# Attention and experts on eight cores: probabilities kept on chip, two heads by 128 queries a slot

## The chip, the cores and the metric

The kernel runs on the 8 cores of one Trainium2 chip. Every core runs the same program on its own 4 of 32 batches; nothing passes between cores. A core has TensorE (PE, matrix products), VectorE (DVE), ScalarE (ACT), GpSimd (POOL) and SyncE (SP, which here issues DMAs), each with a queue of its own that it works off in order; they meet by semaphores. The metric is the device time of the slowest core, in microseconds.

## The reference

One transformer layer on x of 32 x 256 x 128, in f32: attention with 16 heads of 8 dimensions and clipped relative positions for keys and values (offsets from -64 to 64), then a mixture of 8 experts with hidden width 256, of which each token's two best count.

```python
x = x + _L0_attn_ref(_layernorm(x, axis=-1), ...)
x = x + _L0_ffn_ref(_layernorm(x, axis=-1), ...)
# attention
dist = jnp.clip(idx[None, :] - idx[:, None], -R, R) + R
pe_k = rel_emb_k[dist]
pe_v = rel_emb_v[dist]
score = jnp.einsum('bhqd,bhkd->bhqk', q, k) + jnp.einsum('bhqd,qkd->bhqk', q, pe_k)
attn = jax.nn.softmax(score, axis=-1)
ctx = jnp.einsum('bhqk,bhkd->bhqd', attn, v) + jnp.einsum('bhqk,qkd->bhqd', attn, pe_v)
# experts: weights is zero but for the two best gates of a token
layer_mult = jax.nn.silu(layer_w0) * layer_w1
intermediate = jnp.einsum('blnh,nhe->blne', layer_mult, wo_kernel)
output = jnp.einsum('blne,bln->ble', intermediate, weights)
```

## The kernel before

The program is written out by hand, engine by engine: five blocks of code, each with a loop over the same numbered slots (98 slots and two more), and tables that say which step falls into which slot. A unit is 8 heads of one batch, so a core has 8 units. A slot with attention takes one head with all its 256 queries, as two chunks of 128 queries.

**Attention in a slot.** PE makes scores of q and k (`scores`, line 573, bank s_b or h_b), and in the slot's later part the relative logits of the same head number one unit ahead (`rel_logits`, line 557): products of q with a window of 192 key offsets. A logit row is indexed by offset, and it is needed by key, which is a shift by one per query. The shift is made in DRAM: DVE copies the logits to lrow (line 1094), SP stores four heads to lscr (`store_l`, line 322) and reads them back with a row pitch that is one element shorter, as bias (`load_bias`, line 334):

```python
            return bass.AP(lscr.tensor, (half * NC + c) * CST + P - 1, [[IST - 1, P], [PITCH, HU], [1, WIN]])
```

DVE adds bias to the scores and takes the row's maximum in one instruction (line 1145), ACT makes the exponentials (prob, line 955), PE transposes prob (`transposes`, line 583, four blocks of 128 x 128), ACT copies them to pT (line 930).

**Values by offset.** For the second term of ctx the probabilities must be indexed by offset again. SP stores prob to pscr (`store_p`, line 343) and reads the shifted band back as prel (`load_prel`, line 355); PE transposes the band (`band_transposes`, line 596, bank rt_b), ACT copies it to rT. Offsets beyond the band share one value row: POOL multiplies prob with a mask (far, line 457) and DVE sums it (tail). Once in four slots `context` multiplies pT with the values (line 613) and rT with the table ev (line 617), four heads side by side in four column groups of the array, into pv_b.

**Order on SP.** Every four slots SP issues, in this order, two stores of logits, two stores of prob, two loads of bias, two loads of prel. Each load first waits for its store to land, and holds up all that is queued behind it:

```python
                    if 1 <= lu < NU:
                        store_l(lu, half)
                    if 0 <= pu < NU:
                        store_p(pu, half)
                    if 1 <= lu < NU:
                        load_bias(lu, half)
                    if 0 <= pu < NU:
                        load_prel(pu, half)
```

**Batch chain.** Before and after a batch's attention stand its small steps: layer norm, transposes and projection of x, the split of q and k into two parts (hi and lo), `stack` into groups of 32 rows, values, then the context's transposes, output projection, second norm, gate. They share one bank, lx_b, and sit at half slots given by tables.

**Experts.** From slot 33 on a table (`FILL`) gives each slot 0 to 3 halves; an expert j has two halves of six products each (`hidden`, lines 641 to 643, banks h_b and others). ACT makes tanh of the first half (line 913), DVE the silu (line 1243) and the product with the second half (line 1250). Between these two POOL multiplies with the token's weight (line 496). For that PE spreads the weight over 128 rows (`spread`, line 656) and ACT copies it to `we`. `output` (line 669) then sums all 8 experts of a batch in one bank:

```python
                for m in range(NM):
                    last = mm(OB[:, 0:S], wo_sb[:, e, m, :], act_of[j % RING][:, S * m:S * m + S],
                              start=(e == 0 and m == 0), stop=(e == NE - 1 and m == NM - 1))
```

At a batch's end ACT copies the sum, PE transposes it (line 843) and DVE adds it to the residual.

**Order on PE in a slot:** scores, transposes of the head eight slots back, context, logits, batch chain, expert half (with the spread ahead of it and a due output behind), band transposes. Up to slot 33, in each fourth slot, two filler products of 512 columns stand there too (line 741, `BUSY`).

## Time and profile before

| | us |
|---|---|
| median of 3 runs (334.68 to 346.04) | 341.08 |
| the profiled execution | 339.35 |
| its span, slowest core (core 3) | 337.6 |
| span of the quickest core (core 1) | 321.3 |
| PE busy, share of the span | 88% |
| DVE, ACT, POOL busy | 53%, 48%, 27% |
| moved by DMA | 53.48 MB |

The span runs from the first to the last instruction of a core. The profile's page is of core 3; where rows of core 1 are shown, they are from the same execution.
### The profile page before, as it was taken

What the parts mean: (1) busy time and instruction counts of PE and PEld (TensorE: products, weight loads), DVE (VectorE), ACT (ScalarE), POOL (GpSimd) and SP (SyncE); (2) the same over time, 40 slices, a digit from 0 to 9 for tenths busy, and PEclk for the clock granted to TensorE, in tenths of its full rate; (3) what the DMA queues carried; (4) which work ended last, traced back from release to release, by engine and by line L of the source; (5) the groups of instructions that cost most, each with busy time, mean ns of one, the idle gap of its engine ahead of it and who ended that gap; (6) DMA issues with size and microseconds to landing.
All of it is one profiled execution on the core that took longest, in us unless ns stands there. A gap on an engine that the chain in (4) does not pass through costs nothing.

```text
span 337.6 us, 5886 instructions; the slowest of 8 cores (321.3 to 337.6 us)
## 1 busy us (share of the span) xinstructions
PE 295.6 (88%) x1939; PEld 218.8 (65%) x1939; DVE 180.3 (53%) x590; ACT 163.2 (48%) x383; POOL 92.0 (27%) x108
## 2 busy tenths in 40 slices
PE   5777824997999699869999999999999999979995
PEld 1355613664766466548677777777787787768884
DVE  1756722535336565632556675775667733276442
ACT  1324412556537446515366553666676755323331
POOL 3500190063020220100222151213424232344351
PEclk9755555589559978765599995999999999999999
DMA  7479989899969989796576583689783250000000
GB/s 179 118 215 224 223 211 238 194 295 234 219 173 148 232 171 275 163 222 152 149 195 186 159 253 91 178 174 248 209 217 119 62 157 17 0 3 0 13 5 16
DMA packets 77230, 53.48 MB, mean 158 GB/s; under 512 B 4480, under 2 KB 76416, under 8 KB 77200
## 3 DMA queue, kind: packets, MB, share of 16 engines
q1 hardware_dynamic: 77200, 53.11, 64.1%
q8 instruction: 16, 0.26, 0.3%
q14 instruction: 14, 0.11, 0.1%
HBM read 25.84 MB, written 27.26 MB: 157 GB/s over the span
## 4 chain that ended last, share of the span: by engine, by line
PE 56%; DMA 24%; SPq 6%; DVE 5%; issue 3%; POOL 2%; ACT 1%; POOLq 0%; DVEq 0%; ACTq 0%
DMA pscr<-prob 15%; PE pt_b L583 9%; PE o_b L669 7%; PE h_b L641 6%; DMA prel<-pscr 5%; PE s_b L573 4%; PE rt_b L596 4%; PE h_b L643 3%; PE h_b L642 3%; PE pv_b L613 3%; SPq L322 3%; PE lx_b L557 3%; DMA prob<-ek_win 2%; DMA bias<-lscr 2%; PE rt_b L656 2%
## 5 line engine op out<-in xcount | busy, mean ns | idle before, releaser
L496 POOL TENSOR_TENSOR ffn<-ffn,we 128x512 f32<-128x512 f32 x32 | 40.9, 1277 | 105.4 <-DVE ffn L1243 105.4
L955 ACT ACTIVATE prob<-sneg,nmax 128x256 f32<-128x256 f32 x128 | 57.4, 499 | 4.3 <-DVE nmax L1145 4.2
L1145 DVE CUSTOM_DVE_ANT_0 sneg<-s_b,bias 128x256 f32<-128x256 f32 x96 | 36.8, 421 | 35.5 <-PE s_b L573 23.5
L930 ACT ACTIVATE pT<-pt_b 128x512 f32<-128x512 f32 x64 | 38.0, 593 | 32.3 <-PE pv_b L617 24.0
L961 ACT ACTIVATE rT<-rt_b 128x256 f32<-128x256 f32 x64 | 24.6, 384 | 58.1 <-PE rt_b L596 57.5
L583 PE MATMUL pt_b<-small_sb,prob 128*128 128x128 f32 x256 | 48.5, 320 | 0.4 <-ACT pT L930 0.3
L596 PE MATMUL rt_b<-small_sb,prel 128*128 128x128 f32 x128 | 28.7, 310 | 18.4 <-DMA prel<-pscr 18.4
L457 POOL TENSOR_TENSOR far<-prob,small_sb 128x256 f32<-128x256 f32 x32 | 19.7, 638 | 75.8 <-ACT prob L955 75.8
L583 PEld LDWEIGHTS pt_b<-small_sb,prob 128*128 128x128 f32 x256 | 31.5, 158 | 9.8 <-issue 3.7
L641 PE MATMUL h_b<-xw_hi,w_hi 128*128 128x256 f32 x100 | 35.6, 356 | 0.0
L669 PE MATMUL o_b<-ffn,wo_sb 128*128 128x256 f32 x128 | 33.6, 387 | 0.2 <-DVE ffn L1250 0.2
L596 PEld LDWEIGHTS rt_b<-small_sb,prel 128*128 128x128 f32 x128 | 16.6, 154 | 23.2 <-issue 20.4
L642 PE MATMUL h_b<-xw_lo,w_hi 128*128 128x256 f32 x100 | 29.4, 294 | 0.0
L643 PE MATMUL h_b<-xw_hi,w_lo 128*128 128x256 f32 x100 | 29.3, 293 | 0.0
L573 PE MATMUL s_b<-qk 32*128 32x256 f32 x96 | 27.6, 373 | 1.3 <-DVE qk L1067 1.3
L1094 DVE COPY lrow<-o_b 128x384 f32<-128x384 f32 x33 | 18.3, 556 | 19.5 <-PE o_b L557 18.9
L1243 DVE SCALAR_TENSOR_TENSOR ffn<-ffn,h_b 128x512 f32<-128x512 f32 x26 | 17.7, 681 | 14.5 <-ACT ffn L913 14.5
L669 PEld LDWEIGHTS o_b<-ffn,wo_sb 128*128 128x128 f32 x128 | 22.5, 193 | 2.5 <-DVE ffn L1250 0.6
L641 PEld LDWEIGHTS h_b<-xw_hi,w_hi 128*128 128x128 f32 x100 | 20.0, 200 | 5.0 <-issue 1.3
L557 PE MATMUL o_b<-ek,qk 32*128 32x192 f32 x68 | 20.2, 388 | 3.4 <-DVE lrow L1094 3.3
L573 PEld LDWEIGHTS s_b<-qk 32*128 32x128 f32 x96 | 17.3, 223 | 8.9 <-issue 8.6
L613 PE MATMUL pv_b<-pT,val 128*32 128x256 f32 x256 | 21.5, 463 | 1.2 <-ACT rT L961 1.2
(195 smaller groups left out, 522.5 us busy)
## 6 DMA issues: line engine op xcount, KB each, us to landing
lscr<-lrow SPq DMA_DIRECT2D x32, 384.0 KB, 4.9
bias<-lscr SPq DMA_DIRECT2D x32, 384.0 KB, 5.7
pscr<-prob SPq DMA_DIRECT2D x32, 384.0 KB, 7.5
prel<-pscr SPq DMA_DIRECT2D x32, 256.0 KB, 4.4
ffn<-w SPq DMA_DIRECT2D x2, 1024.0 KB, 8.5
lscr<-pT SPq DMA_DIRECT2D x4, 256.0 KB, 6.1
resid<-x SPq DMA_DIRECT2D x4, 128.0 KB, 6.3
out<-resid SPq DMA_DIRECT2D x4, 128.0 KB, 1.8
```

Of the source, the lines that this page charges most:

```text
L496: gp_.tensor_tensor(t_, t_, we[:, j % 2, :].unsqueeze(1).to_broadcast([P, NM, S]), ALU.mult).then_inc(s_agw, 1)
L573: last = mm(score_bank(slot)[:, S * c:S * c + S], qk[rows, b % 2, g, 0, P * c:P * c + P], qk[rows, b % 2, g, 1, :], start=True, stop=True)
L583: last = tr(PT[:, S * kc + P * c:S * kc + P * c + P], prob[:, v % 2, c, n, P * kc:P * kc + P], ident)
L596: last = tr(RT[:, P * c:P * c + P], prel[:, c, n, :], ident)
L613: mm(o_of(m), val[:, b % 2, kc, UH * half + HU * quad + m, :], pT[:, m, kc, :], start=(kc == 0), stop=False)
L641: mm(o_m, w01_hi[:, i, e, cols], xw_hi[:, b % 2, :], start=True, stop=False)
L642: mm(o_m, w01_hi[:, i, e, cols], xw_lo[:, b % 2, :], start=False, stop=False)
L643: last = mm(o_m, w01_lo[:, i, e, cols], xw_hi[:, b % 2, :], start=False, stop=True)
L669: last = mm(OB[:, 0:S], wo_sb[:, e, m, :], act_of[j % RING][:, S * m:S * m + S], start=(e == 0 and m == 0), stop=(e == NE - 1 and m == NM ...
L930: f(pT[:, hp, :, :], PT[:, :].rearrange("p (c s) -> p c s", c=NC), ACT.Copy).then_inc(s_pt, 1)
L955: f(prob[:, u % 2, c, n, :], sneg[:, n % 2, c, :], ACT.Exp, bias=nmax[:, n % 2, c:c + 1], scale=-1.0).then_inc(s_exp, 1)
L1145: V.tensor_tensor_reduce(out=sneg[:, n % 2, c, :], in0=score_bank(UH * u + n)[:, S * c:S * c + S], in1=bias[:, c, n, :], scale=-1.0, scala ...
```

## The change

- **Slots.** A slot takes two heads with 128 queries of one chunk; a window is 8 slots (16 heads, one chunk of one batch), a core has 8 windows. There are 92 slots; expert half h stands in slot 26 + h.
- **Scores and later logits alternate.** `scores_and_logits` issues score, logit, score, logit: the scores of slot s and the logits of slot s + 6 (`LEAD`). The two slots' heads lie in different groups of 32 rows of the array.
- **Logits** still go through lscr. SP stores two slots' logits in one DMA and loads their bias in one; `store_logits` and `load_bias` stand in odd slots. Copies to lrow are done by DVE in even slots and by ACT in odd ones.
- **Probabilities stay on chip.** pscr, prel, the band transposes, rT, far and tail are gone, and so are their DMAs. In their place a table evt holds, for groups of 8 queries, the value rows by key (constant along diagonals, so 24 blocks for each chunk serve all groups). It is made once from windows that SP reads from a small DRAM scratch vscr (1 MB) and POOL corrects (`value_rows`). `value_products` multiplies it with pT, 64 rows of output, two column groups side by side, into bank gx_b. Of each result only the block of a query's own row counts: DVE masks it (`own_rows`, 128 x 1024), and `context` sums it with a selector rsel, next to the products with the values.
- **Expert weights are applied to outputs.** `spread`, `we` and POOL's product are gone. `output` makes tokens by features for one expert, and `add_expert` on DVE multiplies with the token's weight and adds to the residual, so the last transposes go too.
- **Others.** No filler products after the start; constants of the start are made by DVE instead of POOL, and their loads are spread over SP and ACT; lo parts of a batch move from DVE to POOL.

The first place is PE with attention and experts together, one slot before. Names: pt_b<-small_sb,prob are the transposes, rt_b<-small_sb,prel the band transposes, h_b<-xw the expert half.

```order
L573 MATMUL s_b<-qk 128x256 x2
L583 MATMUL pt_b<-small_sb,prob 128x128 x4
L557 MATMUL lx_b<-ek,qk 128x192 x2
L641 MATMUL h_b<-xw_hi,w_hi 128x256
L642 MATMUL h_b<-xw_lo,w_hi 128x256
L643 MATMUL h_b<-xw_hi,w_lo 128x256
L641 MATMUL h_b<-xw_hi,w_hi 128x256
L642 MATMUL h_b<-xw_lo,w_hi 128x256
L643 MATMUL h_b<-xw_hi,w_lo 128x256
L596 MATMUL rt_b<-small_sb,prel 128x128 x2
```

The same place in a slot now:

```order
L503 MATMUL sa_b<-qk 128x256
L496 MATMUL rb_b<-ek,qk 128x192
L503 MATMUL sa_b<-qk 128x256
L496 MATMUL rb_b<-ek,qk 128x192
L601 MATMUL h_b<-xw_hi,w_hi 128x256
L602 MATMUL h_b<-xw_lo,w_hi 128x256
L603 MATMUL h_b<-xw_hi,w_lo 128x256
L601 MATMUL h_b<-xw_hi,w_hi 128x256
L602 MATMUL h_b<-xw_lo,w_hi 128x256
L603 MATMUL h_b<-xw_hi,w_lo 128x256
L543 MATMUL pt_b<-small_sb,prob 128x128 x4
```

Scores (sa_b or sb_b<-qk) and logits (rb_b<-ek,qk) alternate ahead of the expert half, the transposes stand behind it, and the band transposes are gone.

The second place is PE where probabilities meet values, before, once in four slots:

```order
L583 MATMUL pt_b<-small_sb,prob 128x128 x4
L613 MATMUL pv_b<-pT,val 32x256 x8
L617 MATMUL pv_b<-rT,ev 32x128 x8
L557 MATMUL lx_b<-ek,qk 128x192 x2
L641 MATMUL h_b<-xw_hi,w_hi 128x256
```

Now the value products (gx_b<-pT,evt) stand in two following slots of a window:

```order
L543 MATMUL pt_b<-small_sb,prob 128x128 x4
L560 MATMUL gx_b<-pT,evt 64x128 x8
L503 MATMUL sa_b<-qk 128x256
L496 MATMUL rb_b<-ek,qk 128x192
L503 MATMUL sa_b<-qk 128x256
L496 MATMUL rb_b<-ek,qk 128x192
L543 MATMUL pt_b<-small_sb,prob 128x128 x4
L560 MATMUL gx_b<-pT,evt 64x128 x16
```

and the rest in the next two, here the first of them:

```order
L543 MATMUL pt_b<-small_sb,prob 128x128 x4
L577 MATMUL gx_b<-pT,val 32x128 x8
L580 MATMUL gx_b<-mown,rsel 32x128 x4
L577 MATMUL gx_b<-pT,val 32x128 x8
L580 MATMUL gx_b<-mown,rsel 32x128 x4
```

The work of two contexts of four heads has become one stretch of four slots for all 16 heads, in one bank, gx_b.

The third place is SP around the load of the output weights (wo_sb), with a round of four slots before:

```order
L392 DMA wo_sb<-wo 128x16x128
L322 DMA lscr<-lrow 512x1x192 x2
L343 DMA pscr<-prob 512x1x192 x2
L334 DMA bias<-lscr 128x4x192 x2
L355 DMA prel<-pscr 128x4x128 x2
```

and a round of two slots ahead of that load and one behind it now:

```order
L292 DMA lscr<-lrow 512x1x192
L303 DMA bias<-lscr 128x4x192
L329 DMA wo_sb<-wo 128x16x128
L292 DMA lscr<-lrow 512x1x192
L303 DMA bias<-lscr 128x4x192
```

Two stores and two loads of probabilities are gone from each round, and each load of bias follows its own store directly.

```diff
-UH, HU = 8, 4
-UB = H // UH
-NU = NB * UB
+SL = 8
+NU = NB * NC
+NS = SL * NU
+LEAD = 6
...
-BUSY = (9, 0, 10, 0, 2)
...
+EV_AT = (9, 10)
+CTX_AT = (11, 12)
+LOAD_SLOT = (2, 9)
...
+FFN_SLOT = 26
+BUSY = (9, 10)
...
+SLOT_OF = {h: FFN_SLOT + h for h in range(2 * NJ)}
...
+    if c == 0:
+        return [(0, 15 - t)] + ([(1, 31 - t)] if t >= 8 else [])
+    return ([(0, 7 - t)] if t < 8 else []) + [(1, 23 - t)]
...
+            def store_logits(q):
+                c = q // 4 % 2
+                sp.wait_ge(s_ld, q + 1)
+                sp.wait_ge(s_la, q + 1)
+                if q >= 2:
+                    sp.wait_ge(s_br[(q - 2) % 4], 16 * ((q - 2) // 4 + 1))
+                col = (0, P)[c]
+                sp.dma_start(lscr[c, q % 2, :, :, col:col + WIN], lrow[:, q % 3, :, :]).then_inc(s_lw[q % 2], 16)
...
+            def load_bias(q):
+                c = q // 4 % 2
+                sp.wait_ge(s_lw[q % 2], 16 * (q // 2 + 1))
...
+                if q >= 4:
+                    sp.wait_ge(s_ttr, 4 * (q - 3))
+                sp.dma_start(bias[:, q % 4, :, R:R + WIN], by_key(c, q % 2)).then_inc(s_br[q % 4], 16)
...
-            def store_p(u, half):
...
-                    sp.dma_start(pscr[half, c, :, :, col:col + WIN],
-                                 prob[:, u % 2, c, heads, R * c:R * c + WIN]).then_inc(s_pw[half], 16)
...
-            def load_prel(u, half):
...
-                    sp.dma_start(prel[:, c, heads, :], by_offset(half, c)).then_inc(s_pr[half], 16)
...
+                x_ = slot + LEAD
+                if x_ % 2 == 1 and x_ < NS:
+                    store_logits(x_ // 2)
+                    load_bias(x_ // 2)
...
+            def value_rows(c):
...
+                gp_.tensor_tensor(evt[:, c, :, :].rearrange("p n (q d) -> p (n q) d", d=HD),
+                                  ev_raw[:, 64 * first:64 * (first + NEV)].rearrange("p (n d) -> p n d", d=HD),
+                                  edge[:, 1 - c, 0:HD].unsqueeze(1).to_broadcast([P, 8 * NEV, HD]),
+                                  ALU.subtract).then_inc(s_evt, 1)
...
+            def scores_and_logits(s):
...
+                x_ = s + LEAD
...
+                    if s >= 2:
...
+                    logits_taken(x_ - 1 if x_ > LEAD else LEAD - 2)
+                for i in range(2):
+                    if s < NS:
+                        last_s = scores(s, i)
+                    if x_ < NS:
...
-            def band_transposes(v, n):
...
-                    last = tr(RT[:, P * c:P * c + P], prel[:, c, n, :], ident)
...
+            def value_products(w, half):
...
+                pe.wait_ge(s_pt, SL * (w + 1))
...
+                for a in range(4):
+                    terms = [ev_terms(c, 2 * (4 * half + a) + par) for par in range(2)]
+                    for k in range(len(terms[0])):
+                        for par in range(2):
+                            t = 2 * (4 * half + a) + par
+                            kc, at = terms[par][k]
+                            last = mm(GX[64 * par:64 * par + 64, P * a:P * a + P], evt[:, c, at, :],
+                                      pT[:, w % 2, kc, :, 8 * t:8 * t + 8], start=(k == 0),
+                                      stop=(k == len(terms[0]) - 1))
...
+            def context(w, part):
...
+                    pe.wait_ge(s_m, 2 * w + 2)
...
+                for g in (2 * part, 2 * part + 1):
+                    for kc in range(NC):
+                        for m in range(4):
+                            mm(GX[32 * m:32 * m + 32, P * g:P * g + P], val[:, b % 2, kc, 4 * g + m, :],
+                               pT[:, w % 2, kc, 4 * g + m, :], start=(kc == 0), stop=False)
+                    for m in range(4):
+                        last = mm(GX[32 * m:32 * m + 32, P * g:P * g + P], rsel[:, :], mown[:, :, 4 * g + m, :],
...
-            def spread(j, heads):
...
+            def output(j):
...
-                mm(WB, pick[:, e, :], ws[:, b % 2, :], start=True, stop=True).then_inc(s_wb_ps, 1)
...
-                for m in range(NM):
-                    last = mm(OB[:, 0:S], wo_sb[:, e, m, :], act_of[j % RING][:, S * m:S * m + S],
-                              start=(e == 0 and m == 0), stop=(e == NE - 1 and m == NM - 1))
+                for c in range(NC):
+                    for m in range(NM):
+                        last = mm(OUTB[k][:, D * c:D * c + D], act_of[j % RING][:, S * m + P * c:S * m + P * c + P],
+                                  wo_sb[:, e, m, :], start=(m == 0), stop=(m == NM - 1))
...
+                scores_and_logits(slot)
+                for h in HALVES.get(slot, []):
+                    hidden(*divmod(h, 2))
...
+                if 1 <= slot <= NS:
+                    transposes(slot - 1)
...
+                if slot in EV:
+                    value_products(*EV[slot])
+                if slot in CTX:
+                    context(*CTX[slot])
+                for h in HALVES.get(slot, []):
+                    for k in WO_AFTER.get(h, []):
+                        output(k)
...
+            def own_rows(w, half):
+                dve.wait_ge(s_ev_ps, 2 * w + half + 1)
...
+                V.tensor_tensor(mown[:, 4 * half:4 * half + 4, :, :].rearrange("p a h (e q) -> p (a h) e q", e=2),
+                                GX[:, :].rearrange("p (k q) -> p k q", q=8).unsqueeze(2).to_broadcast([P, 64, 2, 8]),
+                                own[:, :, :].unsqueeze(1).to_broadcast([P, 64, 2, 8]),
+                                ALU.mult).then_inc(s_m, 1)
...
+            def add_expert(j):
...
+                o = OUTB[output_bank(j)]
+                dve.wait_ge(s_wo, j + 1)
...
+                for c in range(NC):
+                    V.scalar_tensor_tensor(resid[:, b, c, :], o[:, D * c:D * c + D], wf[:, b % 2, c, e:e + 1],
+                                           resid[:, b, c, :], ALU.mult, ALU.add).then_inc(s_add, 1)
```

## Rows read from the trace of the kernel before

**Rows 1.** Stretches of core 3: length, busy PE, PEld, DVE, ACT, POOL, clock, DMA share, GB/s.
```profile
26.00:55.00 29.00, 14.62 (x65) 10.72 (x66) 14.74 (x54) 9.18 (x20) 10.40 (x9) 0.50 0.95 219
55.00:152.00 97.00, 86.59 (x519) 57.65 (x519) 49.67 (x181) 49.66 (x117) 17.73 (x22) 0.75 0.95 213
152.00:287.00 135.00, 132.49 (x992) 103.70 (x992) 79.01 (x259) 81.50 (x198) 36.76 (x44) 0.91 0.60 160
287.00:337.60 50.60, 44.66 (x293) 37.08 (x293) 24.63 (x63) 16.31 (x37) 18.78 (x16) 0.99 0.02 6
```

**Rows 2.** The chain of waits of core 3, early: start, length, what.
```profile
2.65 6.38 DMA prob<-ek_win
...
22.37 0.40 SPq L334
...
22.81 6.32 DMA bias<-lscr
...
38.68 10.81 DMA pscr<-prob
```

**Rows 3.** DMA issues by tile: count, KB each, median us to landing.
```profile
lscr<-lrow SPq DMA_DIRECT2D x32, 384.0 KB, 4.9
...
pscr<-prob SPq DMA_DIRECT2D x32, 384.0 KB, 7.5
prel<-pscr SPq DMA_DIRECT2D x32, 256.0 KB, 4.4
```

**Rows 4.** Stretches of core 1, columns as in group 1.
```profile
63.00:66.00 3.00, 3.00 (x12) 2.00 (x10) 1.79 (x8) 1.77 (x4) 0.00 (x0) 0.50 0.93 264
72.00:75.00 3.00, 3.00 (x20) 2.16 (x19) 2.11 (x9) 2.63 (x8) 2.92 (x2) 1.00 1.12 208
146.00:271.00 125.00, 122.51 (x996) 96.23 (x997) 78.86 (x261) 81.79 (x199) 36.88 (x45) 1.00 0.75 170
```

**Rows 5.** PE of core 1 in order of time, attention alone.
```profile
101.15 0.79 PE L573 MATMUL h_b<-qk 32*128 32x256 f32 x2
101.87 1.11 PE L583 MATMUL pt_b<-small_sb,prob 128*128 128x128 f32 x4
```

**Rows 6.** PE of core 1 in order of time, attention and experts.
```profile
210.35 1.02 PE L669 MATMUL o_b<-ffn,wo_sb 128*128 128x256 f32 x4
211.21 0.38 PE L596 MATMUL rt_b<-small_sb,prel 128*128 128x128 f32 x2
211.52 0.50 PE L573 MATMUL s_b<-qk 32*128 32x256 f32 x2
211.95 0.65 PE L583 MATMUL pt_b<-small_sb,prob 128*128 128x128 f32 x4
212.53 1.07 PE L613 MATMUL pv_b<-pT,val 128*32 128x256 f32 x16
213.42 0.62 PE L617 MATMUL pv_b<-rT,ev 128*32 128x128 f32 x16
213.97 0.46 PE L557 MATMUL lx_b<-ek,qk 32*128 32x192 f32 x2
214.36 0.39 PE L641 MATMUL h_b<-xw_hi,w_hi 128*128 128x256 f32 x1
...
215.19 0.38 PE L596 MATMUL rt_b<-small_sb,prel 128*128 128x128 f32 x2
```

**Rows 7.** Stores of logits (line 322, core 3).
```profile
DMA to landing us min/median/max: 2.9/4.9/8.8
```

**Rows 8.** PE of core 3 at the start, in order of time.
```profile
14.79 0.36 PE L557 MATMUL s_b<-ek,qk 32*128 32x192 f32 x1
14.80 0.35 PE L557 MATMUL pt_b<-ek,qk 32*128 32x192 f32 x1
```

**Rows 9.** Groups by line and form, core 3: count, busy us, mean ns, idle before.
```profile
L1243 DVE SCALAR_TENSOR_TENSOR ffn<-ffn,h_b 128x512 f32<-128x512 f32 x26 | 17.7, 681 | 14.5 <-ACT ffn L913 14.5
...
L656 PE MATMUL rt_b<-ws,pick 16*128 16x256 f32 x32 | 12.6, 392 | 0.1
```

More of the change, by code:

```diff
@@ L43 @@
 PITCH = WIN + P
+BW = WIN + 2 * R
 VS = 32
@@ L768, in st_pre @@
-            def st_pre(hs):
+            pe.wait_ge(s_selc, 1)
+            stack(0, 0, H0)
+            stack(0, 1, H1)
+            pe.wait_ge(s_ek, 1)
+            pe.wait_ge(s_stk[0], 1)
+            pe.wait_ge(s_stk[1], 1)
+            for n, o in enumerate((RB, PT, SA, SB_)):
+                for i in range(2):
+                    last = rel_logits(n, i, o)
+                last.then_inc(s_l_ps, 1)
+            stack(0, 2, H0)
+            stack(0, 3, H1)
+            values(0)
+            pe.wait_ge(s_stk[2], 1)
@@ L769, in st_pre, with far_out, chain @@
+            def far_out():
+                free(lx_taken)
+                for c in range(NC):
+                    last = mm(LX[:, P * c:P * c + P], farT[:, c, :], wout_sb, start=True, stop=True)
+                last.then_inc(s_far_ps, 1)
+                lx_taken.append((s_bout, 1))
+            def chain(hs):
                 if hs in ROWS_T:
```

1190 lines of the change are left out of this document (459 added, 731 removed).

## The prediction

> **What bounds the kernel now.** I read the stretches of the slowest core first [rows 1]. They part the span into a start up to 26 us, attention alone until the first expert at 152 us (slot 33 of the loop), attention and experts together until 287 us (slot 71), and experts alone until 337.6 us. Two limits take turns. Up to 152 us it is the round trips through DRAM: the DMA engines are 95% busy and move 213 to 219 GB/s, and the chain shows what for. The first reduction waits for a bias load that lands at 29.1 us, and the first band transposes wait for the 10.81 us landing of a store of probabilities [rows 2]. In this stage four slots move three pairs of 384 KB (logits out and back, probabilities out) and one pair of 256 KB [rows 3]; at the rates of rows 1 that fills 13 us, over 3 us a slot. From 152 us on PE is busy 98% of the time: it sets the pace.
>
> PE's busy share hides a second thing. From 63 to 66 us and from 72 to 75 us PE is busy all the time, but the granted clock is 0.50 in the one and 1.00 in the other [rows 4], that is 1.2 and 2.4 GHz. In and before the first, PE had transposes and products of 32 rows, and two filler products of 512 columns; between the two it ran the first products of probabilities and values. Over the attention stage the clock averages 0.75 [rows 1], so the same instruction has two prices: four transposes take 1.11 us at the low level [rows 5] and 0.58 at the high one, from their start to the next [rows 6].
>
> **The change, term by term.** The profiled execution took 339.35 us, 1.75 more than its span and 0.5% less than the median of 341.08; I sum against it, for a slowest core. The number of slots with attention stays 64, and both kernels put about 38 of them beside experts (152 to 287 us before, slots 26 to 63 now), but attention alone falls from 33 slots to 26.
>
> *Start.* The key table stands second in its queue instead of fifth (it took 6.38 us from 2.65 [rows 2]), its three steps on POOL are gone, and the first load waits for one store instead of two. From 29.1 us I take off 4 for the table and 1.5 for the smaller first round: 23.5 us, between 20 and 29.
>
> *Slots 0 to 8.* Gone are stores and reloads of probabilities. New in the same queue are a 1 MB read of value windows and half a megabyte of zero margins, beside 1 MB of expert weights and about 3.5 MB of logits pairs: 6 MB at 219 GB/s [rows 1] is 27.5 us. This is DMA's term, and PE's 1.8 us a slot (below, without value products) hides in it.
>
> *Slots 9 to 25.* SP now does a serial loop for each two slots: store 384 KB, wait for the landing, issue the load. A store lands in 2.9 to 8.8 us, median 4.9 [rows 7], and the issue of the load takes 0.40 [rows 2]: 5.3 us for two slots at the median, 2.65 each. The bias has five slots of lead, so its own flight is covered while slots take over 2 us. PE must be compared with it. At 2.4 GHz eight slots cost 8 x (0.46 for scores with logits + 0.58 for transposes) + 6.6 for the two kinds of value products = 14.9 us, 1.9 a slot; at 1.2 GHz 8 x (0.72 + 1.11) [rows 5] + 13.2 = 27.8, 3.5 a slot. Four of each eight slots now hold products over all 128 rows, so I expect the clock to be up most of the time, and no worse than the 0.75 of today. I take 2.75 a slot, 47 us, and 4 more for the two further megabytes of expert weights (9 us at 219 GB/s, half of it hidden): 51.
>
> *Slots 26 to 63.* PE prices at 2.4 GHz [rows 6]: scores 0.43, transposes 0.58, logits 0.39, one half of an expert 0.83, band transposes 0.31, an output 0.86, the values of four heads 0.89, their band part 0.55. Eight slots before: 8 x 2.54 + 4 x 0.86 + 2 x 1.44 = 26.6 us without the spreads. Core 1 needed 125 us for the 38 slots of this stage at clock 1.00 [rows 4]; less the missing scores and logits of the last slots, that leaves about 1.25 us in eight for the small products of the batch chain.
> What goes: band transposes, spreads, and logits as a time of their own, since scores and logits now stand in different row groups and alternate. Such products start together: at 14.79 and 14.80 us two that follow each other begin 10 ns apart [rows 8]. So 0.82 becomes about 0.46, between 0.43 and 0.82.
> What comes: 24 value products of 64 rows of output in eight slots, each in two records. The nearest row is the band part, 16 records of 128 columns in 0.55 us with four side by side, 34 ns each; with two side by side 69 ns, so 48 records take 3.3 us, between 1.65 and 5.1 (the output's four records of 256 columns in 0.86 are 107 ns per 128 columns, one after the other). Values and selectors: 96 records at 34 ns, 3.3 us against 2.9. The output keeps its columns, 0.86.
> Now eight slots take 8 x (0.46 + 0.58 + 0.83) + 3.4 + 3.3 + 3.3 + 1.25 = 26.3, 3.3 a slot. With a little for in-order waits 3.4: 129 us. The gain here is small, because the value products eat what the transposes leave.
> DVE gains and loses about alike: half the logits copies and the tails leave it, 64 scaled additions and 16 spreads of the value products come. One of these has 1,024 columns; 512 columns take 0.68 us [rows 9], so 1.36, and PE's second half waits for it one slot later, when it has 1.4 us or more of other work.
>
> On the drain between shapes the rows come first: the two scores stream 256 columns each, for which the steps of 0.12 us between an expert's products at the same clock would make 0.24, and they take 0.43. The Trainium skill, "TensorEngine Tiling (Array Packing)", section Key Properties, says that a change of the tiling mode, not of the tile alone, drains TensorE. The trace agrees with about 0.2 us. By that rule the two value shapes add four changes in eight slots, 0.8 us, and stages two and three would take some 6 us more; the logits that no longer stand alone give it back.
>
> *Slots 64 to the end.* Today 50.6 us for 25 halves [rows 1]. Thirteen spreads of up to 0.39 us go [rows 9], 5 us; the value products of the last eight slots now fall here, 6.6; POOL's weighting and the last transposes, which stand between the last expert and the end, give back about 1.3: 51. The last batch's chain of small steps must be done ten slots after its last probabilities, with the experts of the third batch as cover.
>
> Sum: 23.5 + 27.5 + 51 + 129 + 51 + 1.75 = 283.75, and I say **283 us**. Before, the first two stages ended at 152 us and now at 102: this is nearly the whole gain.
>
> **Rivals.** *Faster, 254 us.* Stores land at their least, 2.9 us, so the loop costs 3.3 for two slots and PE at 2.4 GHz sets the early stage: 21 + 22 + 17 x 2.3 + 38 x 3.2 + 48 + 1.75. For it: the queue carries half of today's bytes. Against: only the quickest of 32 stores did so. The Trainium skill, "DMA: Bandwidth & Descriptors", section Anatomy of one DMA, has 2.0 us fixed and bytes at 436 GB/s for a transfer issued from GpSimd; by that an estimate for 384 KB is 2.9 us. The trace agrees with the least landing, not with the median.
> *The low clock stays, 310 us.* The filler products are gone, and PE idles more. Slots 9 to 25 at 3.5 instead of 2.75 are 13 us; if the value products also run one after the other, 1.8 us in eight slots add 14. For it: 0.50 over a fully busy PE [rows 4].
> *In-order queues, 306 us.* In even slots DVE reduces, copies logits and then waits for the tanh, which ACT starts after two exponentials; the next reduction stands behind that, and PE's scores behind the reduction. At 4.0 a slot instead of 3.4 this costs 38 x 0.6 = 23 us.
> *Slower, 382 us.* The logits still go through DRAM, and SP serves one store at a time. If each lands as late as the stores of probabilities do today, 7.5 us in the median [rows 3] and 10.81 in the chain, the middle is 9.15, a loop 9.55, and 32 loops take 306 us: with 23.5 + 51 + 1.75 it is 382. It decides the sign from 7.9 us a landing. Against: those stores share the queue with 2.9 MB in four slots, the new ones with 1.6.
>
> **How the numbers follow.** 283 has a chance of 0.5, with its own range of 270 to 298 from the bounds of start, pairing and overlap; 254 has 0.15, 310 has 0.2, 306 has 0.1 and 382 has 0.05. The range for 8 in 10 is 255 to 313. A difference of 2% is about what a measurement of this kernel can tell. All cases but the last are faster by more than that; I leave 0.03 for landings near the deciding point.
>
> **What would show it.** Right: the first expert at 98 to 106 us; DMA share near 0.6 in the attention stage; stores that land in 4 to 5 us, with SP waiting for them; scores and logits of a slot starting within 0.1 us; 3.2 to 3.5 us a slot beside experts, with PE over 95% busy. Wrong: a reduction that waits for bias loads beside experts, value products at over 5 us in eight slots, DVE or ACT as the last releaser of PE there, or a clock of 0.5 after slot 12.

## The result, and the profile after

The changed kernel takes 304.5 us (median of 10 runs, 302.8 to 307.5) against 341.4 before (10 runs): a ratio of 0.897, 95% interval 0.891 to 0.903. Predicted were 283 us with a range of 255 to 313. So the sign and the place of the gain were as forecast, and the gain is 37 us instead of 58; the time lies in the stated range, but outside the 270 to 298 us that the prediction gave its own case. (Executions in which the cores of one die ran at a lower clock are left out of the times of the experiments below, two of four for e9_pipe_lo.)

The profiled execution took 303.11 us; its slowest core is core 6. The first view gives its stretches, cut at the first reduction, near the first value products, at the first expert (117 us, slot 26) and behind the last scores (columns as in rows 1).

```profile
0.00:26.30 26.30, 14.24 (x61) 7.43 (x61) 9.03 (x25) 5.26 (x9) 5.26 (x12) 0.71 0.48 122
26.30:59.00 32.70, 20.86 (x94) 15.43 (x96) 13.22 (x55) 16.84 (x37) 18.09 (x23) 0.55 0.69 183
59.00:117.00 58.00, 44.84 (x478) 35.26 (x478) 27.28 (x99) 30.97 (x67) 11.94 (x15) 0.77 0.58 161
117.00:254.00 137.00, 129.84 (x1459) 109.81 (x1456) 98.10 (x340) 78.52 (x169) 6.26 (x10) 0.99 0.36 103
254.00:301.30 47.30, 40.82 (x426) 38.29 (x426) 31.83 (x82) 10.18 (x19) 1.65 (x3) 1.00 0.02 7
```

Beside [rows 1]: attention alone shrank from 126 us (26 to 152) to 91 (26.3 to 117), the 38 slots beside experts took 135 and take 137, the end took 50.6 and takes 47. Nearly all that the change brought lies in the stage without experts, as predicted; that stage is still 12 us longer than the 78.5 (27.5 and 51) of the prediction. DMA's share there is 0.58 to 0.69 where it was 0.95, so the bytes no longer fill it.

What fills it shows in the chain of waits of core 6 from 62 us on (start, length, what). Every piece of it for 36 us is a store of logits on its way, SP's issue of a load, and the next store:

```profile
62.85 5.22 DMA lscr<-lrow
...
69.11 9.00 DMA lscr<-lrow
...
78.60 4.63 DMA lscr<-lrow
...
84.73 8.33 DMA lscr<-lrow
...
93.54 5.58 DMA lscr<-lrow
```

The second and the fourth were issued right behind a megabyte of expert weights (w1 at 68.51, wo at 83.82). The rest take about 5 us. Not every core has this chain: from 62 to 111 us transfers make 61 to 76% of it on cores 1, 5, 6 and 7, 21% on core 0, and nothing on cores 2, 3 and 4, where products of PE stand in it instead. The two bounds lie close together. Over the whole run landings go from 2.9 to 10.5 us with a median of 4.2, beside 2.9 to 8.8 and 4.9 in [rows 7] (DMA issues by tile: KB each, median us to landing; beside [rows 3]):

```profile
lscr<-lrow SPq DMA_DIRECT2D x32, 384.0 KB, 4.2
bias<-lscr SPq DMA_DIRECT2D x32, 384.0 KB, 3.6
ffn<-w SPq DMA_DIRECT2D x2, 1024.0 KB, 7.9
...
pT<-vscr SPq DMA_DIRECT2D x1, 1024.0 KB, 10.3
```

Earlier, behind slot 6, the chain runs through a queue that I had not thought of. POOL makes the value table from the megabyte of value windows, and the low parts of batch 1, which the change moved from DVE to POOL, stand behind that; PE's stack waits 9.5 us for them:

```profile
44.23 3.15 POOL evt L377
47.38 1.35 POOL resid L371 x2
48.73 1.22 POOL qk_lo L366
49.96 0.14 issue
50.09 0.55 PE lx_b L477
```

Beside experts PE is the bound. Its instructions in order of time, full clock (beside [rows 6]); the two value-product groups (L560), and a slot's scores (L503) and logits (L496), which start together:

```profile
204.88 1.97 PE L560 MATMUL gx_b<-pT,evt 128*64 128x128 f32 x32
206.78 0.38 PE L503 MATMUL sa_b<-qk 32*128 32x256 f32 x1
206.78 0.46 PE L496 MATMUL rb_b<-ek,qk 32*128 32x192 f32 x2
207.00 0.28 PE L503 MATMUL sa_b<-qk 32*128 32x256 f32 x1
207.21 0.39 PE L601 MATMUL h_b<-xw_hi,w_hi 128*128 128x256 f32 x1
...
208.02 0.60 PE L543 MATMUL pt_b<-small_sb,prob 128*128 128x128 f32 x4
208.55 1.09 PE L560 MATMUL gx_b<-pT,evt 128*64 128x128 f32 x16
209.57 1.16 PE L616 MATMUL lx_b<-wo_sb,ffn 128*128 128x128 f32 x8
210.66 0.38 PE L503 MATMUL sb_b<-qk 32*128 32x256 f32 x1
```

And what PE waits for there (core 6, 117 to 254 us: total, times, longest); four lines with the same releaser, the scaled addition of an expert's output, make 4.9 of the 7 us that PE stands, and these are the longest:

```profile
PE lx_b L685 <- DVE resid L1019: 2.4, 5, 0.5
PE lx_b L456 <- DVE resid L1019: 1.5, 1, 1.5
```

### The profile page after: what moved, and what is told of

It reads as the page before. It is cut to its first block, busy times and chain, and to the rows that moved or that the text cites. A ratio compares the mean times of both kernels' runs of the same rounds, so it can differ in the third digit from the quotient of the medians.

```text
span 301.3 us, 6770 instructions; the slowest of 8 cores (294.5 to 301.3 us)
## 1 busy us (share of the span) xinstructions
PE 250.6 (83%) x2513; PEld 206.2 (68%) x2513; DVE 179.5 (60%) x599; ACT 141.8 (47%) x299; POOL 43.2 (14%) x63
## 4 chain that ended last, share of the span: by engine, by line
PE 53%; DMA 18%; DVE 11%; issue 9%; ACT 3%; POOL 3%; SPq 1%; DVEq 0%; ACTq 0%; POOLq 0%
DMA lscr<-lrow 13%; PE gx_b L560 7%; PE pt_b L543 6%; PE gx_b L577 4%; PE h_b L601 4%; PE lx_b L616 4%; PE gx_b L616 3%; DVE sneg L920 3%; PE h_b L603 3%; PE h_b L602 3%; PE sb_b L503 2%; DVE resid L1019 2%; PE sa_b L503 2%; PE gx_b L580 2%; DMA mown<-ek_win 2%
## 5 line engine op out<-in xcount | busy, mean ns | idle before, releaser
L920 DVE CUSTOM_DVE_ANT_0 sneg<-sa_b,bias 128x256 f32<-128x256 f32 x64 | 24.5, 420 | 34.9 <-issue 19.0
L789 ACT ACTIVATE pT<-pt_b 128x512 f32<-128x512 f32 x64 | 37.5, 586 | 10.5 <-PE pt_b L543 10.4
L920 DVE CUSTOM_DVE_ANT_0 sneg<-sb_b,bias 128x256 f32<-128x256 f32 x64 | 24.5, 421 | 21.9 <-PE sb_b L503 21.9
L496 PE MATMUL rb_b<-ek,qk 32*128 32x192 f32 x120 | 32.0, 351 | 0.9 <-DVE qk L892 0.9
L503 PE MATMUL sb_b<-qk 32*128 32x256 f32 x64 | 17.8, 362 | 15.8 <-DVE lrow L908 15.8
L931 DVE TENSOR_TENSOR mown<-gx_b,own 128x1024 f32<-128x1024 f32 x16 | 19.6, 1223 | 16.5 <-PE gx_b L560 16.5
L560 PE MATMUL gx_b<-pT,evt 128*64 128x128 f32 x384 | 28.0, 302 | 1.1 <-DVE resid L1019 0.5
L560 PEld LDWEIGHTS gx_b<-pT,evt 128*64 128x64 f32 x384 | 23.6, 152 | 4.8 <-issue 2.1
L503 PEld LDWEIGHTS sb_b<-qk 32*128 32x128 f32 x64 | 10.8, 210 | 21.7 <-DVE nmax L920 10.7
L496 PEld LDWEIGHTS rb_b<-ek,qk 32*128 32x128 f32 x120 | 20.8, 216 | 1.4 <-issue 1.1
L577 PE MATMUL gx_b<-pT,val 128*32 128x128 f32 x512 | 21.2, 285 | 0.4 <-DVE mown L931 0.2
L602 PEld LDWEIGHTS h_b<-xw_lo,w_hi 128*128 128x128 f32 x104 | 19.7, 189 | 0.0
## 6 DMA issues: line engine op xcount, KB each, us to landing
pT<-vscr SPq DMA_DIRECT2D x1, 1024.0 KB, 10.3
```

The source lines that it names most:

```text
L496: return mm(o[:, WIN * i:WIN * i + WIN], qk[rows, b % 2, g, 0, P * c:P * c + P], ek[rows, c, :], start=True, stop=True)
L503: return mm(SCORE[s % 2][:, S * i:S * i + S], qk[rows, b % 2, g, 0, P * c:P * c + P], qk[rows, b % 2, g, 1, :], start=True, stop=True)
L560: last = mm(GX[64 * par:64 * par + 64, P * a:P * a + P], evt[:, c, at, :], pT[:, w % 2, kc, :, 8 * t:8 * t + 8], start=(k == 0), stop=(k = ...
L577: mm(GX[32 * m:32 * m + 32, P * g:P * g + P], val[:, b % 2, kc, 4 * g + m, :], pT[:, w % 2, kc, 4 * g + m, :], start=(kc == 0), stop=False)
L602: mm(o_m, w01_hi[:, i, e, cols], xw_lo[:, b % 2, :], start=False, stop=False)
L789: f(pT[:, w % 2, :, h0:h0 + 5:4, :], PT[:, :].rearrange("p (c h q) -> p c h q", c=NC, h=2), ACT.Copy).then_inc(s_pt, 1)
```

## The experiments

Theory 1, after this reading: slots 9 to 25 are paced by SP's serial loop of store, landing and load, and lose some 7 us more to the megabytes ahead of two stores; slots 3 to 8 lose to the POOL hold and the same loop, each covering the other; beside experts PE's own work is the bound. Rivals: the bytes themselves; PE at the low clock; in-order waits. The kernel before, run beside them, took 334.9 us (one execution, beside the first four), and medians of 342.1 (second four) and 345.0 (e9 to e11, and e12); the changed kernel itself was not run again, so a few us between groups tell little, and ratios of different groups compare to 1 or 2% at best. The last three columns are steadier: the time from the first reduction to slot 9, from there to slot 26, and from there to the last transposes, in the profiled execution, as the median of the eight cores.

| run | edit | us (median, range) | ratio to before, 95% | slots 0 to 8 | 9 to 25 | 26 to 63 |
|---|---|---|---|---|---|---|
| changed kernel |  | 304.5 (302.8 to 307.5) | 0.897 (0.891 to 0.903) | 30.4 | 56.4 | 138.3 |
| e1_lo | low parts on DVE | 302.7 (300.1 to 303.8) | - | 29.7 | 57.8 | 137.0 |
| e2_loads | weights loaded by ACT's queue | 297.8 and 301.3 | - | 33.1 | 49.6 | 137.4 |
| e3_lo_loads | both | 301.8 (301.1 to 301.8) | - | 29.4 | 56.6 | 138.0 |
| e4_apart | scores, then logits | 305.4 (302.5 to 306.8) | - | 30.1 | 57.9 | 137.6 |
| e5_pipe | SP's loop opened | 297.4 (297.2 to 298.4) | 0.868 (0.859 to 0.876) | 30.7 | 51.9 | 139.8 |
| e6_fill | fillers in slots 8 to 24 | 300.6 (297.7 to 301.7) | 0.879 (0.870 to 0.887) | 30.8 | 53.1 | 136.9 |
| e7_no_vp | no value products | 298.4 and 300.3 | - | 30.3 | 56.7 | 135.4 |
| e8_logits_own | logits behind the expert half | 315.6 (314.9 to 317.4) | 0.921 (0.914 to 0.928) | 30.0 | 59.4 | 148.4 |
| e9_pipe_lo | e5 and e1 | 297.1 and 298.1 | - | 28.2 | 51.6 | 138.0 |
| e10_late | three chain steps later | 301.0 (298.7 to 301.9) | 0.869 (0.859 to 0.879) | 30.2 | 57.1 | 133.4 |
| e11_all | e5, e1, e10, one filler a slot | 294.0 (291.1 to 294.8) | 0.848 (0.834 to 0.862) | 29.4 | 51.8 | 134.0 |
| e12_shift | e11, weights loaded later | 293.1 (292.5 to 295.3) | 0.848 (0.837 to 0.859) | 26.9 | 52.9 | 134.1 |

**e1_lo.** The low parts of batch 1 leave POOL's queue.

```diff
-                    if hs in HI_LO:
+                    if HI_LO.get(hs, 1) != 1:
                         lo_parts(HI_LO[hs])
...
+                if HI_LO.get(hs) == 1:
+                    dve.wait_ge(s_hi, 2)
+                    dve.wait_ge(s_stk_ps, 4)
+                    V.tensor_tensor(qk_lo[:, :, :], qk32[:, :, :], qk_hi[:, :, :].bitcast(F32),
+                                    ALU.subtract).then_inc(s_lo, 1)
```

> The changed kernel with one move: the low parts of batch 1 (1.27 us) are made on VectorE in the same slot, not on GpSimd, where they stand behind the value windows (10.6 us of waiting). Theory 1 (the store and reload round trip on SyncE's queue bounds this stage too): PE's stack comes some 8 us earlier, but the store issued at 43.15 us still lands at 51.4 behind a megabyte of expert weights, so the next bias is late all the same: 301 to 304 us against 304.5. Theory 2 (the hold on GpSimd is itself the bound there): 8 to 9 us less, 295 to 297.

302.7 us: theory 1. PE's wait for the low parts falls to 2.8 us on core 1 and is gone from its chain, and two stores of 9 us (others: 5) stand there in the same microseconds, one beside the value windows, the next behind the first megabyte of weights:

```profile
31.78 9.02 DMA lscr<-lrow
...
41.84 8.99 DMA lscr<-lrow
```

**e2_loads and e3_lo_loads.** The two `dma_start` of weights move, with their conditions, from SP's loop to ACT's, ahead of the exponentials of the same slots; e3 has e1's edit too.

```diff
-                    sp.dma_start(stage.rearrange("p (n h) -> p n h", n=NE),
+                    act.dma_start(stage.rearrange("p (n h) -> p n h", n=NE),
...
-                    sp.dma_start(wo_sb[:, :, :, :], wo.rearrange("n (m p) e -> p n m e", p=P)).then_inc(s_wo_in, 16)
+                    act.dma_start(wo_sb[:, :, :, :], wo.rearrange("n (m p) e -> p n m e", p=P)).then_inc(s_wo_in, 16)
```

> The changed kernel with one move: the three 1 MB loads of expert weights are issued by ScalarE in the same slots, not by SyncE. Theory 1 (stores wait in SyncE's queue behind those megabytes): the landings of 9.0 and 8.3 us fall to about 5, so two loops get 3.5 us shorter, and the first one hides behind the GpSimd hold: 296 to 299 us. Rival A (the bytes take the DMA engines' time from whatever queue): 302 to 305. Rival B (slots 9 to 25 are bound by PE at the low clock, not by SyncE): 303 to 306.

> Both moves together. Theory 1, with the GpSimd hold and the megabyte in the queue covering each other in slots 3 to 8: more than the sum of the two alone, 10 to 15 us, 289 to 294. If the two add up plainly: 294 to 298. If neither is the bound: 302 to 305.

297.8 and 301.3 us for e2, between theory 1 and rival A, and 301.8 for e3, at the edge of "neither". My part of theory 1 that put the late landings down to the place in SP's queue falls. In e2 ACT issues w1 at 59.95 us, and the store that SP issues at 60.49 in a queue without that load takes longer still (the chain of core 2):

```profile
60.49 10.15 DMA lscr<-lrow
```

The Trainium skill, "DMA: Bandwidth & Descriptors", section Issuing engines are not separate DMA queues, says that DMAs of SP, ACT and POOL run on the same 16 DMA engines and interleave. The trace agrees: 10.15 us from two queues, 9.00 from one.

Rival A does not follow in full, though. Core 2 is the slowest core of that execution, and the metric goes by it; on six of the eight cores slots 9 to 25 took 48.9 to 51.3 us, against 55.7 to 59.3 in the changed kernel. The store beside w1 took 7.3 to 10.3 us on all eight, as slow as before (7.7 to 9.4). Slots 0 to 8 got longer at the same time, since ACT issues the first megabyte at 28 to 31 us, beside the value windows, instead of 39.8 to 42.5, and PE's wait for the low parts grows to between 10.1 and 14.7 us. The same stage on core 6, in the changed kernel and in e2 (columns as in rows 1):

```profile
57.10:116.45 59.35, 46.19 (x484) 36.15 (x484) 27.62 (x102) 32.56 (x71) 13.31 (x17) 0.76 0.59 162
57.20:106.09 48.89, 43.76 (x482) 34.15 (x482) 27.69 (x102) 32.65 (x72) 12.46 (x16) 0.81 0.63 180
```

So moving the loads did help the median core: both stages together take 82.8 us instead of 86.8, and its span is 293.2 instead of 297.3, though the landings beside w1 are no faster. In e3 that is gone again (297.1), and no run shows why.

**e4_apart.** The same four products of a slot, scores first, then logits.

```diff
-                for i in range(2):
-                    if s < NS:
+                if s < NS:
+                    for i in range(2):
                         last_s = scores(s, i)
-                    if x_ < NS:
+                    last_s.then_inc(s_s, 1)
+                if x_ < NS:
+                    for i in range(2):
                         last_l = rel_logits(x_, i, RB)
```

> The changed kernel with the two scores of a slot first and its two logits after them, instead of alternating; the same products in the same slots. My price for the alternation (0.43 + 0.39 against 0.42 measured in a slot) gives 32 slots beside experts x 0.4 = 13 us more, 315 to 319 us, and nothing in slots 9 to 25, where PE waits. Rival (products in different row groups overlap in any order, so the order buys nothing): 303 to 306.

305.4 us: the rival. Alternation in the program buys nothing; PE of core 6 shows the first logits, third in the program, starting with the first score, and the four taking 0.42 us as before:

```profile
193.87 0.38 PE L503 MATMUL sb_b<-qk 32*128 32x256 f32 x1
193.87 0.46 PE L496 MATMUL rb_b<-ek,qk 32*128 32x192 f32 x2
194.09 0.28 PE L503 MATMUL sb_b<-qk 32*128 32x256 f32 x1
194.29 0.39 PE L599 MATMUL h_b<-xw_hi,w_hi 128*128 128x256 f32 x1
```

**e8_logits_own** asks the same question the other way: the logits stand behind the expert's half.

```diff
                 for h in HALVES.get(slot, []):
                     hidden(*divmod(h, 2))
+                logits(slot)
```

> The changed kernel with the logits of a slot issued behind the expert's half instead of beside the scores; up to slot 25 nothing lies between, so only the 32 slots beside experts with logits change. If the neighbourhood of scores and logits is what hides the logits: 32 x (0.35 to 0.39) = 11 to 12.5 us more, 314 to 318. If scores and logits overlap with whatever stands beside them, or PE is not the bound there: 303 to 307.

315.6 us, 11.1 more: as priced. Two scores alone take 0.43 us (201.41 to 201.84, core 7), as much as scores and logits together did, and the logits now take their own 0.4 to 0.6:

```profile
201.41 0.50 PE L503 MATMUL sb_b<-qk 32*128 32x256 f32 x2
201.84 0.39 PE L601 MATMUL h_b<-xw_hi,w_hi 128*128 128x256 f32 x1
...
202.74 0.46 PE L496 MATMUL rb_b<-ek,qk 32*128 32x192 f32 x2
203.30 0.66 PE L685 MATMUL lx_b<-small_sb,cT 128*128 128x128 f32 x4
```

So what hides the logits is that they stand next to products of another row group with nothing between, in whatever order. How much of the 0.4 us is the overlap, and how much the change of shape that a stretch of their own brings, these two runs do not part.

**e5_pipe.** The store of the next two slots goes ahead of the load that waits for the last one.

```diff
                     store_logits(x_ // 2)
-                    load_bias(x_ // 2)
+                    if x_ // 2 > 3:
+                        load_bias(x_ // 2 - 1)
+                    if x_ == NS - 1:
+                        load_bias(x_ // 2)
```

> The changed kernel with SyncE's loop opened: the store of the next two slots is issued ahead of the load that waits for the store before it, so a landing is no longer waited for between two stores. Theory 1 (the round trip of 4.7 to 9 us for two slots paces slots 9 to 25): the stage of 58 us loses most of its PE idle time of 13 us and more where the clock then stays up; first expert at 98 to 105 us instead of 117, 286 to 293 us in all. Rival A (what the queue has to carry is the bound, in whatever order): the first expert within 3 us of before, 301 to 306. Rival B (the load, now issued later, comes late for its slot and the reduction waits for it instead): 304 to 312.

297.4 us, between the two: 7 less, and 0.868 against 0.897, of which some 1% is the kernel before. In slots 9 to 25 the median core gains 4.5 us. On the slowest core the loop was the pace: the chain's shares by line from 62 to 111 us are, in the changed kernel (core 6),

```profile
by line: DMA lscr<-lrow 66.9%; DMA bias<-lscr 8.6%; SPq L303 3.0%; issue 2.4%; PE pt_b L543 2.1%; PE lx_b L699 2.0%; DVE sneg L920 2.0%; SPq L329 1.9%; ACT prob L775 1.9%; PE lx_b L692 1.4%; PE lx_b L477 1.1%; PE sb_b L503 1.0%; SPq L326 1.
```

and in e5 (core 7):

```profile
by line: PE gx_b L563 18.7%; PE pt_b L546 12.8%; issue 12.7%; PE gx_b L580 8.4%; PE sa_b L506 4.0%; PE sb_b L506 4.0%; PE gx_b L583 3.7%; DVE sneg L923 3.2%; ACT prob L778 3.0%; DVE lrow L911 2.9%; PE lx_b L688 2.6%; ACT cT L858 2.5%; DVE m
```

No transfer is left in it: PE's products follow as the next bound, value products first, at a granted clock that stays at 0.76 from 57 to 110 us. Of the other cores two show what rival B had in mind: bias loads make 50% of the chain of core 1 and 39% of that of core 3 from 57 to 106 us. The first expert comes at 103.9 to 111.1 us on the eight cores, where it came at 111.4 to 117.1.

**e6_fill.** Two filler products in each of slots 8 to 24.

```diff
                 scores_and_logits(slot)
+                if 8 <= slot < FFN_SLOT - 1:
+                    for _ in range(2):
+                        mm(H0[:, 0:S], wqkv_sb[:, 0:P], wqkv_sb[:, 0:S], start=True, stop=True)
```

> The changed kernel with two filler products (128 x 256, 32 bit) after the scores of each of slots 8 to 24, into a bank that nobody reads; 34 fillers, 15 us of PE at 2.4 GHz. Theory 1 (SyncE's round trips pace these slots): the granted clock there goes up from 0.77, the time does not fall: 303 to 308 us. Rival (the low clock is the bound there): 4 to 10 us less, 294 to 300.

300.6 us, at the edge of both: 4 less. The clock did go up to 0.99 (core 5; 0.77 in the changed kernel), and PE's 56.3 busy us hold the fillers:

```profile
59.00:117.00 58.00, 56.28 (x598) 44.43 (x598) 32.05 (x119) 34.99 (x74) 11.97 (x15) 0.99 0.61 172
```

PE, fillers included, is idle in slots 9 to 25 for 1.1 to 2.0 us, and they take 52.6 to 53.8 us on all eight cores. So the low clock was a second bound close behind the loop, worth some 4 us by itself.

**e7_no_vp.** The loop over value products becomes one product of 512 columns per half.

```diff
-                            last = mm(GX[64 * par:64 * par + 64, P * a:P * a + P], evt[:, c, at, :],
...
+                last = mm(GX[:, :], w_[:, 0:P], w_[:, 0:512], start=True, stop=True)
```

> The changed kernel without its value products: the 24 products of a window are left out, and one product of 512 columns in each half writes the bank instead, so the output lacks the relative values. Theory (beside experts PE is the bound, and the value products cost what they take): 2.9 us less 0.5 in eight slots, 4.75 times, and once more in the tail: 13 to 14 us less, 290 to 293. Rival (in-order waits of DVE and ACT set the pace there): less than half of that, 298 to 303.

298.4 and 300.3 us, 4 to 6 less instead of 13: the rival's number, though not by its reason alone. PE's idle time between 117 and 254 us grows from 7.2 to 9.6 us, and the mean clock over the run falls from 0.88 to 0.83. Stretches of core 6 (columns as above) show how the two hang together: PE stands 2.5 us behind a scaled addition (1.5 us in the changed kernel), 1.6 of them in the second line, and the clock is at the low level after it. It falls again at 177 us, after a gap of 0.8 us.

```profile
144.00:147.00 3.00, 3.00 (x24) 2.60 (x23) 2.60 (x7) 1.40 (x4) 0.00 (x0) 1.00 0.75 238
147.00:150.00 3.00, 1.40 (x11) 1.06 (x10) 2.70 (x7) 1.13 (x3) 0.73 (x1) 1.00 0.56 147
150.00:153.00 3.00, 2.10 (x18) 1.74 (x22) 1.43 (x5) 1.82 (x4) 0.00 (x0) 0.56 0.37 121
```

The value products' 2.9 us in eight slots are thus work that mostly covers waits and keeps the clock up.

**e9_pipe_lo.** The edits of e5 and e1 together.

> The opened loop on SyncE, and the low parts of batch 1 made on VectorE. Each was tried alone: the loop 297.3 us, the low parts 302.7. In the run with the opened loop PE still stood 9.1 us for the low parts on GpSimd. If that hold was covered by the round trips and is laid bare now: 6 to 8 us less than 297.3, 289 to 292. Rival (the bias load of slots 6 and 7, issued at 43.7 us behind two megabytes, comes late in its place): 295 to 298.

297.1 and 298.1 us: the rival, though slots 0 to 8 get 2.5 us shorter than in e5 in the median core. The stack no longer waits, and the reduction of slot 6 starts at 48.0 us all the same, as its bias load is issued only at 43 us. SP's queue of core 5 shows what lies ahead of it, the value windows (L315) and a megabyte of weights (L329):

```profile
31.22 0.68 SPq L315 DMA_DIRECT2D pT<-vscr  x1
...
32.57 0.62 SPq L329 DMA_DIRECT2D ffn<-w  x1
34.48 4.37 SPq L292 DMA_DIRECT2D lscr<-lrow  x1
43.00 0.36 SPq L303 DMA_DIRECT2D bias<-lscr  x1
```

**e10_late.** Three chain steps half a slot later.

```diff
-PRE = {"SUMS": (-16, 0), "NORM": (-14, 1), "ROWS_T": (-13, 0), "PROJECT": (-12, 0), "HI_LO": (-12, 1),
+PRE = {"SUMS": (-16, 0), "NORM": (-14, 1), "ROWS_T": (-13, 1), "PROJECT": (-12, 0), "HI_LO": (-12, 1),
...
-POST = {"CX0": (13, 0), "CX1": (21, 0), "CN_T": (22, 1), "OUT_PROJ": (23, 1), "NORM2": (24, 1), "XS": (25, 0),
+POST = {"CX0": (13, 1), "CX1": (21, 1), "CN_T": (22, 1), "OUT_PROJ": (23, 1), "NORM2": (24, 1), "XS": (25, 0),
```

> The changed kernel with three small PE steps of the batch chain (row transposes, both context transposes) moved from ahead of a slot's probability transposes to behind them, so the scaled additions that free their bank have 0.5 us more. Waits of PE for these additions are 4.9 us of the stage beside experts, and one of 1.5 us stands ahead of 3 us at the low clock. Theory (these in-order waits are what the stage has over PE's own work): 4 to 6 us less, 298.5 to 300.5. Rival (the wait moves to the next step): 303 to 306.

301.0 us, 3.5 less by the medians: theory, a little short of its range. That step alone is of the size of the differences between groups of runs, but the stage shows it on every core: slots 26 to 63 take 133.3 to 134.1 us on seven cores and 137.1 on one, where they took 136.1 to 139.8, and e11 and e12, with the same edit, keep it (133.3 to 134.1). PE's waits for the scaled additions fall from 4.9 to 2.1 us, and all its waits there from 7.2 to 4.4 in the median core; the clock rises with it. Core 0, in the changed kernel and in e10:

```profile
115.41:254.14 138.73, 131.48 (x1465) 111.52 (x1464) 98.59 (x340) 79.03 (x169) 6.24 (x10) 0.98 0.36 102
112.39:245.71 133.32, 128.98 (x1465) 109.04 (x1464) 98.73 (x340) 78.24 (x169) 6.25 (x10) 1.00 0.37 107
```

**e11_all.** The edits of e5, e1 and e10, and e6's with one product instead of two, from slot 2 on.

> Opened loop, low parts on VectorE, the three steps moved, and one filler product (128 x 256, 32 bit) in each of slots 2 to 24. If round trips and the low clock bound the early stage together: granted clock over 0.9 before the first expert, that expert at 96 to 101 us, 281 to 287 in all. Rival (with the loop open the bytes are the bound, and fillers only add PE work): 288 to 294.

294.0 us: the rival's range, 10 less than the changed kernel. The clock rose as expected (core 5, 59 to 117 us), but the first expert comes at 104.7 to 111.7 us, no earlier than in e5, and slots 9 to 25 take what they took there: with the loop open the fillers gave nothing more, and stand in the chain themselves, with 17.6% of it from 62 to 111 us. What e11 has over e5 lies beside experts, by e10's edit. The stage on core 5:

```profile
59.00:117.00 58.00, 54.11 (x568) 41.92 (x567) 32.45 (x118) 33.43 (x71) 11.97 (x15) 0.91 0.56 161
```

**e12_shift.** e11 with the weights in slots 6, 13 and 18.

```diff
-LOAD_SLOT = (2, 9)
-WO_SLOT = 14
+LOAD_SLOT = (6, 13)
+WO_SLOT = 18
```

> The kernel with all four moves, and the three loads of expert weights issued in slots 6, 13 and 18 instead of 2, 9 and 14. In that kernel PE stood from 41 to 48 us for the bias of slots 6 and 7, whose load was issued 7.7 us late behind the value windows and the first megabyte of weights. If that megabyte is what it waits for: 3 to 5 us less than 294.4, 289 to 292. Rival (the megabyte costs the same a few slots later, now that PE and the queue run close to each other): 293 to 296.

293.1 us: the rival. Slots 0 to 8 get 2.5 us shorter and slots 9 to 25 1.1 longer in the median core, and the slowest core keeps little of it. The ratio of 0.848 is the best seen, with that of e11.

## Why the prediction was right, and where not

By its own terms, on core 6 (slot 9 begins at 57.1 us, slot 26 at 116.5, the last transposes at 254.3):

| term | predicted | measured |
|---|---|---|
| start | 23.5 | 26.3 |
| slots 0 to 8 | 27.5 | 30.8 |
| slots 9 to 25 | 51 | 59.4 |
| slots 26 to 63 | 129 | 137.8 |
| slots 64 to the end | 51 | 47.0 |
| outside the span | 1.75 | 1.8 |
| sum | 283.75 | 303.1 |

**Right.** That the first two stages bring nearly the whole gain; that SP's serial loop is the pace of the slowest core in slots 9 to 25, at 5.0 to 5.7 us for two slots without a weight load (predicted 5.3), shown by e5; that scores and logits of different row groups run as one (0.42 us, predicted 0.46), shown by e8; that value products pair up (2.9 us in eight slots, predicted 3.3); that PE sets the pace beside experts (95% busy, and e8's 0.35 us a slot came out in full).

**Luck, and the signs.** Only the outer range holds 304.5 us. The nearest rivals, 306 and 310, came close to the number by reasons that were at work only in part: PE's waits beside experts cost 7 us where the rival of in-order queues added 23, and the early stage is as long as the low clock would make it, but on the slowest core by way of the loop. Of my signs of being right, the first expert at 98 to 106 us (111.4 to 117.1 on the eight cores) and 3.2 to 3.5 us a slot beside experts (3.63) failed. Of my signs of being wrong, two came: DVE as the last releaser of PE, and a clock of 0.50 after slot 12, which begins at 67 us on core 6:

```profile
84.00:87.00 3.00, 3.00 (x23) 2.48 (x23) 1.01 (x6) 2.11 (x5) 0.94 (x2) 0.50 0.84 189
108.00:111.00 3.00, 3.00 (x15) 2.41 (x15) 1.62 (x7) 0.92 (x2) 0.00 (x0) 0.50 0.41 115
```

**Slots 0 to 8, the step that failed.** I took them for bytes over bandwidth. The share of DMA is 0.69, not full: a serial loop with value windows and weights in flight takes 9 us a round, and the low parts that moved to POOL stand behind the same windows. I had costed moves past POOL's queue at nothing and named no waiter there. e1 and e5 show that neither the hold nor the loop alone is the price there: the stage stays at 29.7 and 30.7 us in the median core (30.4 before them). Both together (e9) give 28.2, and the first weights loaded later (e12) 26.9, about the predicted 27.5.

**Slots 9 to 25, too small by 8.** The two weight loads cost 7 us (9.0 and 8.3 against 5.2), not 4: half of it was to be hidden, and in a serial loop nothing hides a slower landing. From another queue the store beside a load is as slow (e2), though six cores then came to the 51 us that I had forecast. The rest lies at both ends of the stage, where the chain runs over PE at the low clock. I took the clock to be up most of the time, and no worse than 0.75; it was 0.55 up to 59 us and 0.77 from there, with stretches at 0.50. At 3.5 us a slot (59.4 / 17) this stage came out as the low-clock rival had it, but by way of the loop: in the median core fillers alone give it 3.3 us, the open loop 4.5, and both together (e11) 4.6, since the two bounds lie close together.

**Slots 26 to 63, too small by 9.** From the start of each product to the start of the next, 38 slots on PE: scores with logits 16.2 us (predicted 17.5), transposes 20.5 (22.0), expert halves 34.0 (31.5), outputs 18.7 (16.2), value products 13.6 (15.7), values with selectors 15.6 (15.7), chain 11.8 (5.9), waits 7.0 (4). The chain was mis-sized: I had taken it as what was left of the time before, 1.25 us in eight slots, and stacks, projections, values and context transposes of the batches that fall into these slots now make 2.5. An output I left at 0.86 because its columns stay; split into eight records of 128 columns instead of four of 256 it takes 1.04. Why the expert halves took 2.5 more is not taken apart. The waits are mostly for scaled additions on DVE, the cost of the weights' new place, and e10 shows what they are worth: with three steps moved behind the transposes the stage is 4.9 us shorter in the median core, over half of what I had missed; as the last releaser of PE they were on my list of signs against me, though at 5 us, not the rival's 23. PE's share is 95%, not over it.

**The end, too large by 4.** I added 6.6 us for value products to PE's work there; PE is idle for 6.5 of its 47 us. e7, which leaves the value products out here too, doesn't settle it: the end takes 47.3 us in the median core (46.9 in the changed kernel), with PE idle about as long and the clock at 0.93 to 0.95 on cores 0, 6 and 7 instead of 1.00.

## What to carry to other kernels

When bytes leave a queue, ask next whether the queue's issuer waits for a landing between two transfers: that round trip, not the bandwidth, can then be the pace, and a large load in flight lengthens it from whatever queue it comes. Open the loop (next store ahead of the load that waits), and expect the engine behind it, at the clock that it has in that stage, a few us later. A run's time is that of its slowest core: read the stages of the others too before you say that a move did nothing (e2). Size small steps by counting their instructions in the new slots, not by what an older sum leaves over.

## What the runs showed of the hardware

- In e4 logits that stand behind a second score in the program start 0.22 us ahead of it in the records (193.87 and 194.09). The Trainium skill, "TensorE: Matmul & The Clock Gate", section The mechanism, says that products start and end in program order; the records of this run differ, and the 0.42 us for the four bears them out.
- A megabyte loaded beside a store of 384 KB takes that store from about 5 us to between 7 and 10: 7.1 to 9.4 from the same queue (changed kernel, w1 and wo, eight cores), 7.3 to 10.3 from another (e2, w1).
- Leaving out work on PE lowered its clock: without the value products the mean fell from 0.88 to 0.83, and 13 us of predicted gain came to 4 to 6 (e7); fillers raised it from 0.77 to 0.99 in their stage (e6).
